# Four cross-attention layers on eight cores: both pieces of an attention step side by side in one PSUM bank

**Profile.** How to read it: one execution, slowest core, us unless ns; L and a number is a source line. 1 busy time by engine, 2 the same in 40 slices (tenths; PEclk the granted TensorE clock), 3 DMA queues, 4 the chain that set the end, 5 groups by cost and what they waited for, 6 DMA issues and landing times.

```text
span 754.3 us, 11929 instructions; the slowest of 8 cores (736.0 to 754.3 us)
## 1 busy us (share of the span) xinstructions
PE 642.1 (85%) x4665; PEld 476.5 (63%) x4665; DVE 423.3 (56%) x799; ACT 328.3 (44%) x591; POOL 241.3 (32%) x213
## 2 busy tenths in 40 slices
PE   4597888798989968697887977789999969999996
PEld 3364555464657656575755755577888867777774
DVE  5866565465863363156257354755666437565754
ACT  2045347356585456327506513524342333454341
POOL 5502154124155033517602633643443210020101
PEclk9769789898999977988989987979999997999999
DMA  5707006215024621752452467115332053400000
GB/s 124 180 20 193 19 16 157 85 45 112 21 66 126 158 68 57 223 171 82 120 160 86 119 187 182 36 32 136 109 113 83 27 138 101 119 8 2 29 1 29
DMA packets 50712, 70.50 MB, mean 93 GB/s; under 512 B 6764, under 2 KB 21696, under 8 KB 50656
## 3 DMA queue, kind: packets, MB, share of 16 engines
q1 hardware_dynamic: 43504, 57.94, 29.1%
q10 hardware_dynamic: 7152, 11.80, 5.1%
HBM read 51.22 MB, written 16.25 MB: 89 GB/s over the span
## 4 chain that ended last, share of the span: by engine, by line
PE 38%; DMA 9%; DVE 5%; ACT 3%; POOL 3%; issue 1%; SPq 1%; DVEq 0%; POOLq 0%; ACTq 0%
PE jobs L290 9%; PE attended L656 6%; PE scores_t L290 5%; DMA bounce<-natural 5%; PE scores_t L621 4%; PE scores L585 4%; PE attended L290 3%; PE scores L290 3%; PE scores_t L626 3%; DMA key_stack<-bounce 2%; DMA weights_k_raw<-w_wk 2%; DMA weights_b_raw<-w_wo 1%; SPq L1505 1%; PE scores_t L605 1%; DVE x_split L1098 1%
## 5 line engine op out<-in xcount | busy, mean ns | idle before, releaser
L833 ACT ACTIVATE probs<-scores_t 128x512 f32<-128x512 f32 x256 | 148.1, 599 | 150.6 <-PE scores_t L626 149.6
L1028 DVE TENSOR_REDUCE minus_max<-scores 128x1 fp32r<-128x512 f32 (+1 forms) x192 | 125.8, 678 | 106.6 <-PE scores L585 105.6
L585 PE MATMUL scores<-key_stack,query_stack 97*128 97x256 f32 (+1 forms) x384 | 127.5, 399 | 52.5 <-DMA key_stack<-bounce 21.0
L585 PEld LDWEIGHTS scores<-key_stack,query_stack 97*128 97x128 f32 x384 | 71.9, 216 | 102.0 <-issue 41.0
L626 PE MATMUL scores_t<-query_stack,key_stack 101*128 101x256 f32 (+1 forms) x512 | 113.0, 307 | 17.8 <-ACT probs L833 17.5
L626 PEld LDWEIGHTS scores_t<-query_stack,key_stack 101*128 101x128 f32 (+1 forms) x512 | 100.1, 209 | 38.7 <-ACT probs L833 23.1
L1037 DVE RECIPROCAL reciprocals<-attended 128x128 f32<-128x128 f32 x80 | 74.3, 942 | 58.0 <-PE attended L656 58.0
L656 PE MATMUL attended<-probs,ones 128*32 128x256 f32 x1024 | 79.0, 432 | 2.9 <-DVE reciprocals L1037 2.9
L656 PE MATMUL attended<-probs,values 128*32 128x256 f32 x1024 | 74.5, 412 | 0.0
L853 ACT ACTIVATE query_stack<-scores_t 5x512 fp32r<-5x512 f32 (+2 forms) x48 | 35.1, 732 | 64.3 <-PE scores_t L605 63.2
L1018 DVE CUSTOM_DVE_ANT_0 scores<-scores,mask_clamped 128x256 f32<-128x256 f32 x128 | 51.2, 447 | 19.2 <-PE scores L585 18.6
(11 more groups left out here) (184 smaller groups left out, 980.0 us busy)
## 6 DMA issues: line engine op xcount, KB each, us to landing
bounce<-natural SPq DMA_DIRECT2D x28, 512.0 KB, 3.9
query_stack<-bounce SPq DMA_DIRECT2D x48, 256.0 KB, 4.5
key_stack<-bounce SPq DMA_DIRECT2D x24, 256.0 KB, 3.9
ff_chunk_raw<-w_fc SPq DMA_DIRECT2D x16, 256.0 KB, 2.7
ff_chunk_raw<-w_proj SPq DMA_DIRECT2D x16, 256.0 KB, 2.7
key_stack<-bounce SPq DMA_DIRECT2D x24, 128.0 KB, 4.2
ctx_raw<-ctx SPq DMA_DIRECT2D x4, 512.0 KB, 6.8
weights_b_raw<-w_wk ACTq DMA_DIRECT2D x2, 1024.0 KB, 8.3
```

The source lines that it names most:

```text
L585: last = pe.matmul(SB[:, n % 2, i * layer.keys:(i + 1) * layer.keys], stack_q(u, ROW1 + 1, qt, q0 + i * P, P), keys, start=True, stop=True)
L833: act.activation(PR[:, steps[u, s] % 2, j, :], AB[:, v % 2, :], ACT.Exp, scale=layer.scale).then_inc(act_done, 1)
L1028: dve.tensor_reduce(dst, src, AX.X, ALU.max, negate=True).then_inc(maxima_done, 1)
```

**Starting point.**

| what | value |
|---|---|
| time, median of 3 runs | 753.14 us (752.77 to 755.92) |
| span of the profiled execution, slowest core | 754.3 us |
| TensorE busy | 642.1 us (85%) |
| VectorE busy | 423.3 us (56%) |
| ScalarE busy | 328.3 us (44%) |
| attended by ones, by values: busy | 79.0 us, 74.5 us |
| reciprocals: 80, mean | 74.3 us, 942 ns |
| VectorE idle before a reciprocal, ended by an attended piece | 58.0 us |
| TensorE waits for reciprocals | 2.9 us, once |

**Computes.**

```
q, k, v = heads(x @ Wq), heads(ctx @ Wk), heads(ctx @ Wv)
attn = softmax(q @ k.T * scale + mask)          # exp(s - max) / sum
out = attn @ v                                  # layer 0 also attn @ (v * v)
x = x + out @ Wo                                # layers 1 to 3; layer 0 scales by a deviation
```

**Modification.** The two banks named `attended` held sums (bank 0) and numerators (bank 1) of every group. Now a group has one bank, even and odd groups in turn, with sums in its first half and numerators in its second, written as one accumulation. Both pieces follow slot 1 of the next step. The semaphore of the sums goes, so the reciprocals wait for the values too; a new group's first piece waits for the multiplication of the group before last. The order in `ends` is as it was.

```diff
--- before.py
+++ after.py
@@ -134,8 +134,8 @@
                     script.append(("R", u, s + 1))
                 elif j == 1 and s + 1 == layer.steps and in_step:
                     script.append(rows)
-                if s > 0 and j % 2:
-                    script.append(("A", u, s - 1, j // 2))
+                if s > 0 and j == 1:
+                    script.extend([("A", u, s - 1, 0), ("A", u, s - 1, 1)])
                 if s > 0 and s % layer.out_steps == 0 and j:
                     script.append(("N", u, s // layer.out_steps - 1, j - 1))
                 if s == 0 and open_before:
@@ -486,8 +486,7 @@
     x_hi, x_lo, c_hi, c_lo = sem("x_hi"), sem("x_lo"), sem("c_hi"), sem("c_lo")
     scores_ready, maxima_done = sem("scores_ready"), sem("maxima_done")
     act_ready, act_done = sem("act_ready"), sem("act_done")
-    sums_ready, av_done, recip_done, norm_done = (
-        sem("sums_ready"), sem("av_done"), sem("recip_done"), sem("norm_done"))
+    av_done, recip_done, norm_done = sem("av_done"), sem("recip_done"), sem("norm_done")
     a_hi, a_lo = sem("a_hi"), sem("a_lo")
     job_ready, bank_free, lo_done = sem("job_ready"), [sem("bank_free0"), sem("bank_free1")], sem("lo_done")
     nat_stored = [sem(f"nat_stored{n}") for n in range(NAT_SLOTS)]
@@ -634,12 +633,10 @@
                 if part == 0:
                     pe.wait_ge(act_done, banks["T", u, s, 3] + 1)
                     if s % layer.out_steps == 0:
-                        wait(pe, recip_done, 2 * g)
+                        wait(pe, norm_done, g - 1)
                     if g == first_group_after_ff:
                         pe.wait_ge(ff_done, 4)
                 else:
-                    if s % layer.out_steps == 0:
-                        wait(pe, norm_done, g)
                     if s == 0 and layer.name == 0:
                         pe.wait_ge(v_ready, u + 1)
                     elif s == 0:
@@ -653,12 +650,13 @@
                     for c in range(4):
                         head, k0 = transposed(layer, s, c)[2:]
                         lhs = vals[:, k0 + kk, 32 * head + side:32 * head + side + 32] if part else ones
-                        last = pe.matmul(OB[32 * c:32 * c + 32, part, 0:TOK], lhs,
+                        last = pe.matmul(OB[32 * c:32 * c + 32, g % 2, part * TOK:(part + 1) * TOK], lhs,
                                          PR[:, steps[u, s] % 2, c, kk * TOK:(kk + 1) * TOK],
-                                         start=s % layer.out_steps == 0 and kk == 0,
-                                         stop=s % layer.out_steps == layer.out_steps - 1 and kk == 1,
+                                         start=s % layer.out_steps == 0 and kk == 0 and part == 0,
+                                         stop=s % layer.out_steps == layer.out_steps - 1 and kk == 1 and part == 1,
                                          tile_position=(0, 32 * c))
-                last.then_inc(av_done if part else sums_ready, 1)
+                if part:
+                    last.then_inc(av_done, 1)
 
             def job_inputs(u, job):
 
@@ -1031,21 +1029,20 @@
 
                 layer, g = UNITS[u][0], groups[u, o]
                 if half == 0:
-                    dve.wait_ge(sums_ready, steps[u, (o + 1) * layer.out_steps - 1] + 1)
+                    dve.wait_ge(av_done, steps[u, (o + 1) * layer.out_steps - 1] + 1)
                     wait(dve, norm_done, g)
                 cols = slice(half * P, (half + 1) * P)
-                dve.reciprocal(RC[:, cols], OB[:, 0, cols]).then_inc(recip_done, 1)
+                dve.reciprocal(RC[:, cols], OB[:, g % 2, cols]).then_inc(recip_done, 1)
 
             def do_normalise(u, o):
 
                 layer, g = UNITS[u][0], groups[u, o]
                 dve.wait_ge(recip_done, 2 * g + 2)
-                dve.wait_ge(av_done, steps[u, (o + 1) * layer.out_steps - 1] + 1)
                 if layer.name == 0:
                     slot = o // 2
                     if o % 2 == 0:
                         wait(dve, gathered[slot], 128 * u)
-                    dve.tensor_tensor(AF[:, slot, (o % 2) * TOK:(o % 2 + 1) * TOK], OB[:, 1, 0:TOK], RC[:, :],
+                    dve.tensor_tensor(AF[:, slot, (o % 2) * TOK:(o % 2 + 1) * TOK], OB[:, g % 2, TOK:2 * TOK], RC[:, :],
                                       ALU.mult).then_inc(norm_done, 1)
                     return
                 if u == 4 and o == 0:
@@ -1053,7 +1050,7 @@
                         dve.wait_ge(gathered[slot], 128 * 4)
                 elif o == 0:
                     dve.wait_ge(job_ready, jobs[u - 1, "O1"] + 1)
-                dve.tensor_tensor(AS_RAW[:, LO, o, :], OB[:, 1, 0:TOK], RC[:, :], ALU.mult).then_inc(norm_done, 1)
+                dve.tensor_tensor(AS_RAW[:, LO, o, :], OB[:, g % 2, TOK:2 * TOK], RC[:, :], ALU.mult).then_inc(norm_done, 1)
                 dve.wait_ge(norm_done, g + 1)
                 dve.tensor_copy(AS[:, HI, o, :], AS_RAW[:, LO, o, :]).then_inc(a_hi, 1)
                 if (u, o) in attended_on_dve:
```

**Outcome.** New time over old: 1.023, so slower.

| what | before | after |
|---|---|---|
| time, median of 4 runs each | 752.95 us | 772.03 us |
| ratio, 95% interval | | 1.023 (1.0176 to 1.0284), slower |
| span of the profiled execution, slowest core | 754.3 us | 768.0 us |
| TensorE busy | 642.1 us | 642.9 us |
| VectorE busy | 423.3 us | 426.3 us |

What follows compares the result with a forecast made beforehand. The prediction took TensorE and VectorE to share the limit where the change acts. Its terms, 7 + 7 + 2 - 6 - 3 = +7 us on the kernel before, gave 760 us, range 743 to 770 us.

Steps and rivals of the forecast that it cites:

- Later reciprocals in the groups inside a unit: First layer, 12 inner groups: VectorE's chain starts 0.86 us later, 0.8 us lost net per group, about 7 us.
- The four boundaries where the last two pieces stay two slots apart: Units 1, 2, 3 and 9: VectorE stands at the first reciprocal about 2.1 us longer, holding back two maxima; 7 us.
- The two unit ends with the output product right behind: At the two closed ends, 0.86 us lost each, 2 us together.
- The last layer loses nothing, because TensorE is fed there: Last layer: it keeps TensorE fed; there and in the middle layers 6 us of the saving count as kept.
- The saving of 0.32 us for each adjacent pair: In 54 steps not last of a unit, side-by-side pieces save about 0.32 us each, at most 17 us.
- Six us of that saving kept, and 3 us of loss hidden in waits on DMA: Middle and last layers keep 6 us of the adjacency saving; the few remaining DMA waits hide some 3 us of loss.

Runs made afterwards that it cites:

- together alone: Kernel before, with both pieces of a step after slot 1 of the next step; old banks, first reciprocal waiting for sums alone: 756.8 us, ratio 1.0043.
- together, with the wait: Kernel before, with both pieces of a step side by side and the first reciprocal waiting for values, not sums; old banks kept: 768.6 us, ratio 1.0233.
- both moves: Kernel after, with last pieces of the four opened units side by side, and reciprocals of inner groups one slot later: 756.89 us, ratio 1.0068.

**Why the prediction was right in its sign and missed in its size.**

The measured outcome, 2.3% slower, has one main cause: in the changed kernel the first reciprocal of each group waits for the product with the values, and VectorE, which takes its work in order, holds back the row maxima queued behind it. With the pieces side by side, the old banks and a first reciprocal that waits for the sums alone the kernel took 756.8 us (+0.4%); with that reciprocal's wait set to the values and nothing else altered it took 768.6 us (+2.3%), as the whole change does. With the changed kernel's reciprocals still waiting for the values, but placed one slot later in VectorE's order, and the last two pieces of a unit side by side everywhere, it took 756.89 us (+0.7%).

That VectorE's queue is strictly first in, first out is stated by the Trainium skill ("PSUM — Partial Sum Buffer", section "Engine vs sequencer instructions"), and the traces agree: scores finished at about 192.4 us had their maximum started at 192.96 us, right behind the reciprocal that had waited for the pieces.

Point by point:

- **Later reciprocals in the groups inside a unit, 0.8 us each in the first layer, 7 us.** Right for a step of the first layer that ends a group: it went from 4.95 to 5.79 us. Only half of that is the reciprocal's wait, as the step takes 5.38 us with the pieces side by side and the old wait. Putting the reciprocals one slot later in VectorE's order took 0.9% off again, about 7 us, but that is the gain in all layers, so its agreement with the 7 us is luck.
- **The four boundaries where the last two pieces stay two slots apart, about 2 us each, 7 us.** The mechanism was right, and at the start of unit 9 the size too: a step took 9.26 us before and 11.19 after. At the start of unit 3 VectorE stood still 3.11 us, but the step grew by 0.23 us alone, since TensorE had waited 2.32 us for ScalarE there before. Bringing these pieces together took off 0.55%, about 4 us, so the term was somewhat too large, as far as overlapping intervals allow to say.
- **The two unit ends with the output product right behind, 0.86 us each.** Right at the end of the last unit: from its last product with ones to its last multiplication it took 2.92 us and takes 3.80 (medians of the 8 cores).
- **The last layer loses nothing, because TensorE is fed there.** Wrong. In layer 3 a step that ends a group became longer, 6.56 to 6.81 us, because scores products wait 0.3 to 0.4 us for maxima there too. The step inside a group became 0.33 us shorter, so the saving was nearly all given back: two steps take 13.04 us, where they took 13.12.
- **The saving of 0.32 us for each adjacent pair.** Its size was right where TensorE alone sets the pace: 6.56 to 6.23 us in layer 3. The Trainium skill ("TensorEngine Tiling (Array Packing)", section "Key Properties") says that a change of the tiling mode drains TensorE; the trace agrees, with two pieces in a row starting 0.89 us apart, where a piece followed by scores took 1.00 us and slowed the products beside it.
- **Six us of that saving kept, and 3 us of loss hidden in waits on DMA.** This is the step that failed. With the pieces side by side and nothing else altered the kernel took 0.4% more, 3 us, where these credits and a first layer at no extra cost meant a gain. The prediction had the first layer's saving inside its 0.8 us per group and put nothing for the cost of bunching the slots there, which in most of the steps inside a group is more than the 0.32 us of piece time saved; in layer 3 the reciprocal's wait took the saving back. Nor did waits on DMA hide anything: TensorE's waits for the transfers of keys and queries grew from 23.6 to 29.2 us (mean of 8 cores).

The last point in lines of the trace. Timelines of core 3, layer 0, the same step inside a group (step 6 of unit 1), in the kernel before and in the one with the pieces together alone:

```profile
149.81 1.07 PE L656 MATMUL attended<-probs,ones 128*32 128x256 f32 x16
...
154.09 1.07 PE L656 MATMUL attended<-probs,ones 128*32 128x256 f32 x16
```

```profile
143.73 1.07 PE L656 MATMUL attended<-probs,ones 128*32 128x256 f32 x16
144.62 1.05 PE L656 MATMUL attended<-probs,values 128*32 128x256 f32 x16
145.59 0.50 PE L585 MATMUL scores<-key_stack,query_stack 97*128 97x512 f32 x1
...
146.18 0.40 PE L585 MATMUL scores<-key_stack,query_stack 97*128 97x512 f32 x1
...
146.88 0.51 PE L585 MATMUL scores<-key_stack,query_stack 97*128 97x512 f32 x1
...
147.47 0.50 PE L585 MATMUL scores<-key_stack,query_stack 97*128 97x512 f32 x1
...
148.14 1.07 PE L656 MATMUL attended<-probs,ones 128*32 128x256 f32 x16
```

VectorE in that second timeline:

```profile
146.13 1.98 DVE L1028 TENSOR_REDUCE minus_max<-scores 128x1 fp32r<-128x512 f32 x3 [1.49 <-PE scores L585]
```

The step takes 4.41 us, where it took 4.28. Four slots now follow each other without a piece between. TensorE could do one in 0.48 us (two products 0.24 us apart), but they start 0.59 to 0.70 us apart: three row maxima in a row take 1.98 us, 0.66 us each, and there are two banks of scores, so the third product (146.88) waits for the first maximum, which began at 146.13. Spread out, a piece after every second slot had given VectorE and ScalarE that time. In step 2 of unit 3, where ScalarE has copies of a projection product besides its exponentials, ScalarE is the one that falls behind:

```profile
226.64 0.50 PE L626 MATMUL scores_t<-query_stack,key_stack 101*128 101x256 f32 x2 [0.71 <-ACT probs L833]
```

This step takes 6.08 us (core 3), where it took 5.22. Such steps differ much: where all cores agree, a step inside a group of layer 0 takes from 0.50 us less to 0.86 us more, and by the medians of the 8 cores the 16 of them take 4.0 us more in sum, while the 12 that end a group take 1.9 us less. In layer 3 a slot has 0.95 us of TensorE work, more than the about 0.7 us that VectorE needs for its mask and maximum, and adjacency pays.

Where in the kernel the difference arises, by the last multiplication of a unit, median of the 8 cores of one profiled execution each, against the kernel before:

| end of | changed kernel | together alone | together, with the wait | both moves |
|---|---|---|---|---|
| layer 0 (unit 3) | +13.1 us | +4.5 | +12.6 | +5.9 |
| layer 2 (unit 7) | +15.0 | +1.8 | +12.5 | +2.1 |
| layer 3 (unit 9) | +19.6 | +0.2 | +14.5 | +2.4 |

Layer 0 makes two thirds of the loss. Single executions differ by a few us, as the +0.2 beside the timed +3 us shows, so only the large steps of this table count. So the forecast of 760 us had the wait's cost about right in sum (7 + 7 + 2 = 16 us; the one wait measures 14), though not place by place, and took off 9 us of credits, where all but the wait adds 3 us; the measured 772 us lies 2 us above its range. The saving on TensorE was taken as real wherever TensorE was busy, without asking whether VectorE and ScalarE could follow slots that come closer together.

What stays open is how the rest of 0.7% and 0.4% in the two best variants adds up. The bunched slots of layer 0 are a part of it (4.0 us in the steps inside a group), but so are longer waits for the transfers of keys and queries: 30.8 us with the pieces together alone, against 23.6 before. How much of either the projection jobs hide was not measured by itself, nor was the share that the granted clock has in the changed kernel's loss (0.907 against 0.911, mean of the cores of one profiled execution each).

**What to carry to other kernels.**

Merging two results into one bank merged their readiness here: the reader of the earlier one now waits for the later. On an in-order engine the price is not that wait but all the work queued behind it, so before merging, look at what stands behind the reader in its engine's order, and put the reader behind the work that others wait for. And work spread between short slots is a pause for the engines that follow; pulling it together saves its own switching cost only where a slot of the leading engine is longer than that of its followers.

**What the runs showed of the hardware that was not expected.**

A piece of 16 matmul records of 32 columns costs 1.18 us between full-width products and 0.86 to 0.89 us behind another piece: TensorE loses about 0.3 us by going to 32-column weights and back, spread over three places (0.09 us before, 0.11 to 0.14 us at its end, 0.1 us in the product that follows). The same saving of about 0.3 us per step became a gain of 0.33 us in layer 3 and, in most of the steps of layer 0 on which all cores agree, a loss of 0.13 to 0.86 us.
